# Coefficients placed per half chunk, query groups in their own buffers, four weight loads issued after the query stacks

## The edit

1. `place(c)` issues four DMAs for a chunk, two for each bank's three pairs. Those of bank n wait only until PE has finished bank n of chunk c - 2. Each buffer has one semaphore for each bank, and PE waits for bank 1's only before its fourth pair. DVE waits for both.
2. The input of the first decays, `dec_in`, is no longer multiplied out by DVE. ACT makes the eight columns by eight activations with a scale instead of by one. DVE copies only `u`, 64 columns in place of 128.
3. `coefficients(0)` stands ahead of `fraction(4)`. ACT's `negate_sines(2)` stands behind `phase_part(7)`; it stood behind `phase_part(5)`.
4. Each query group has its own `q_hi` and `q_lo`. The waits at t = 4 on ACT and DVE are gone.
5. Loads 12 and 13 are issued together with 14 and 15, behind the 12 stack DMAs of group 0.
6. To make room, `x_norm` shares the bytes of later tiles, `o_lo` those of `q_hi0`, `q_lo0`, and `h2_t` takes `q_hi1`, `q_lo1`.

```diff
             def place(c):
                 u = c % 2
-                k = CHUNKS[c][1]
-                if c >= 2:
-                    sp.wait_ge(positions_summed, 2 * (c - 1))
                 sp.wait_ge(coef_ready, 2 * c + 2)
-                for h in range(2):
-                    rows = slice(h * MODES, (h + 1) * MODES)
-                    sp.dma_start(gt[u][rows, h, :, 0:k, :]...,
-                                 dense[u][rows, :, 0:k, :, :]...).then_inc(coef_placed[u], 16)
+                for n in range(2):
+                    i0, i1 = n * BANK_J, min((n + 1) * BANK_J, CHUNKS[c][1])
+                    if c >= 2:
+                        sp.wait_ge(positions_summed, 2 * (c - 2) + n + 1)
+                    for h in range(2):
+                        rows = slice(h * MODES, (h + 1) * MODES)
+                        sp.dma_start(gt[u][rows, h, :, i0:i1, :]...,
+                                     dense[u][rows, :, i0:i1, :, :]...)\
+                            .then_inc(coef_placed[u][n], 16)
...
             for gg in range(GG):
-                if gg == 0:
-                    for n in range(KD + SLOTS, KD + SLOTS + 2):
-                        load_weight(n)
                 sp.wait_ge(query_high, REP * (gg + 1))
                 stack_queries(nc.sync, query_high_stacked, gg, 0, q_hi)
...
                 if gg == 0:
-                    for n in range(KD + SLOTS + 2, NW):
+                    for n in range(KD + SLOTS, NW):
                         load_weight(n)
...
-            act.wait_ge(dec_in_ready, 1)
-            a.activation(dec0, dec_in[:, :, :], ACT.Exp).then_inc(decay_ready, 1)
+            for l in range(L0):
+                ins = a.activation(dec0[:, :, l], sm["ar"], ACT.Exp, scale=float(l * L1))
+            ins.then_inc(decay_ready, 1)
...
-            phase_part(4)
-            phase_part(5)
             negate_sines(2)
-            phase_part(6)
-            phase_part(7)
+            for n in range(4, PHASE_PARTS):
+                phase_part(n)
             negate_sines(3)
...
                 act.wait_ge(query_summed, t + 1)
-                if t == REP:
-                    stacked_high(act, 0)
-                a.activation(q_hi[:, :, t % REP, :],
+                a.activation(q_hi[t // REP][:, :, t % REP, :],
...
-            k2 = ch.mark(v.tensor_copy(u_ar, small[:, 2:4, :]))
-            ch.wait(k2)
-            tt(dec_in[:, :, :], bcast(u_ar[:, 1, :], 2, L0), ..., ALU.mult).then_inc(dec_in_ready, 1)
+            ch.link(v.tensor_copy(u_first, s["u"]))
...
                 if c >= 2:
-                    dve.wait_ge(coef_placed[u], 32 * (c // 2))
+                    for placed in coef_placed[u]:
+                        dve.wait_ge(placed, 32 * (c // 2))
...
+            coefficients(0, 4)
             fraction(4)
-            coefficients(0, 5)
...
-                if t == REP:
-                    stacked_low(dve, 0)
-                tt(q_lo[:, :, t % REP, :], ...
+                tt(q_lo[t // REP][:, :, t % REP, :], ...
...
                 pe.wait_ge(e1_ready, 4 * c + 4)
-                pe.wait_ge(coef_placed[u], 32 * (c // 2 + 1))
...
                 for i in range(k):
+                    if i % BANK_J == 0:
+                        pe.wait_ge(coef_placed[u][i // BANK_J], 32 * (c // 2 + 1))
```

More of the change, by code:

```diff
@@ L138, in build @@
         e_imag = sb("e_imag", [P, NJ, L0], stack=ea)
-        dec_in, frac_first = (frac[n][:, :, :].rearrange("p a n -> p (a n)").rearrange("p (j l) -> p j l", l=L0)
-                              for n in (1, 2))
+        frac_first = frac[2][:, :, :].rearrange("p a n -> p (a n)").rearrange("p (j l) -> p j l", l=L0)
         steps_i = frac[0][:, :, :].rearrange("p a n -> p (a n)")[:, 0:NPH + NDEC].bitcast(I32)
@@ L151, in build @@
         eb = ExitStack()
-        kept = [("w_hi", [P, KD, D], F32R), ("w_lo", [P, KD, D], F32R), ("q_hi", [P, NB, REP, T], F32R),
-                ("q_lo", [P, NB, REP, T], F32R), ("k_stack", [P, NB, GG, GJ, T], F32R),
+        kept = [("w_hi", [P, KD, D], F32R), ("w_lo", [P, KD, D], F32R), ("q_hi0", [P, NB, REP, T], F32R),
+                ("q_lo0", [P, NB, REP, T], F32R), ("q_hi1", [P, NB, REP, T], F32R), ("q_lo1", [P, NB, REP, T], F32R),
+                ("k_stack", [P, NB, GG, GJ, T], F32R),
                 ("q_stack0", [P, NB, GJ, REP * T], F32R), ("kv_tok", [P, NB, 2, KVB, HD], F32),
@@ L156, in build @@
                 ("group_sel", [P, NG, P], F32R)]
-        w_hi, w_lo, q_hi, q_lo, k_stack, q_stack0, kv_tok, q_bf, k_bf, x_tok, group_sel = [sb(*k, stack=eb) for k in kept]
+        w_hi, w_lo, q_hi0, q_lo0, q_hi1, q_lo1, k_stack = [sb(*k, stack=eb) for k in kept[0:7]]
+        q_hi, q_lo = (q_hi0, q_hi1), (q_lo0, q_lo1)
+        en = ExitStack()
+        x_norm = sb("x_norm", [P, NB, D], stack=en)
+        en.close()
+        q_stack0, kv_tok, q_bf, k_bf, x_tok, group_sel = [sb(*k, stack=eb) for k in kept[7:]]
         xt_hi = sb("xt_hi", [P, KD, NT], F32R, stack=eb)
         xt_lo = sb("xt_lo", [P, KD, NT], F32R, stack=eb)
-        x_norm = sb("x_norm", [P, NB, D], stack=eb)
         bst = sb("bst", [P, NC, 12], stack=eb)
@@ L175, in build @@
         o_hi = [sb(f"o_hi{n}", [P, D], F32R, stack=ec) for n in range(NB)]
-        h2_t = [q[:, :, :, :].bitcast(F32).rearrange("p b r t -> p (b r) t") for q in (q_hi, q_lo)]
+        h2_t = [q[:, :, :, :].bitcast(F32).rearrange("p b r t -> p (b r) t") for q in (q_hi1, q_lo1)]
         row_max = sb("row_max", [P, GG, P // NH, NH], stack=ec)
@@ L182, in build @@
         sb("room", [P, 256], stack=ec)
+        o_lo = []
         for name, shape, dt in kept:
-            sb(name + "_place", shape, dt, stack=ec)
+            if name in ("q_hi0", "q_lo0"):
+                o_lo.append(sb(f"o_lo{len(o_lo)}", [P, D], F32R, stack=ec))
+            else:
+                sb(name + "_place", shape, dt, stack=ec)
         eq = ExitStack()
@@ L190, in build @@
         sb("h2_room", [P, NB * GJ * REP * T - NB * D], stack=ec)
-        o_lo = [sb(f"o_lo{n}", [P, D], F32R, stack=ec) for n in range(NB)]
         cst = sb("cst", [P, NB, 12], stack=ec)
@@ L214, in build @@
         grown, em2 = bank[1][:, 0:NJ], bank[1][:, NJ:2 * NJ]
-        u_ar = bank[6][:, 0:2 * NJ].rearrange("p (k j) -> p k j", k=2)
+        u_first = bank[6][:, 0:NJ]
         priv = {n: bank[2][:, k * NJ:(k + 1) * NJ]
@@ L245, in build @@
         run_begun = sem("run_begun")
-        coef_placed = [sem(f"coef_placed{n}") for n in range(2)]
+        coef_placed = [[sem(f"coef_placed{u}_{n}") for n in range(2)] for u in range(2)]
         sums_ready = sem("sums_ready")
```

19 lines of the change are left out of this document (7 added, 12 removed).

## The program it belongs to

```python
# 1. token mixer: a diagonal state-space kernel, used as the new activations h (16, 128, 1024)
dt  = exp(log_dt);  A = -exp(inv_A_real) + 1j * A_imag;  dtA = A * dt[:, None]
Cc  = B * x_complex * (exp(dtA) - 1) / A          # x (16, 128, 64, 2) is read as C
h   = 2 * einsum('chn,hnl->chl', Cc, exp(dtA[:, :, None] * arange(1024))).real
# 2. attention on layernorm(h): 32 query heads of width 32, 8 key/value groups, causal, T = 128
h   = h + attention(layernorm(h), Wq, Wkv, Wo) + bo
# 3. router on layernorm(h): softmax over 64 experts, top 8, weighted sum of expert biases
flat = layernorm(h);  h = h + flat * w_sum + w_dense @ expert_bias
```

## The kernel as it stood

| what | us |
|---|---|
| median of 2 runs | 204.95 (204.56 to 205.34) |
| the profiled execution, its own time | 204.51 |
| its span, slowest core (core 0) | 202.8 |
| spans of the 8 cores | 194.4 to 202.8 |

### One profiled run, no edit

How to read it: one execution, slowest core, us unless ns; L and a number is a source line. 1 busy time by engine, 2 the same in 40 slices (tenths; PEclk the granted TensorE clock), 3 DMA queues, 4 the chain that set the end, 5 groups by cost and what they waited for, 6 DMA issues and landing times.

```text
span 202.8 us, 3024 instructions; the slowest of 8 cores (194.4 to 202.8 us)
## 1 busy us (share of the span) xinstructions
PE 159.2 (79%) x1056; PEld 133.9 (66%) x1056; DVE 145.3 (72%) x316; ACT 96.7 (48%) x175; POOL 114.6 (57%) x106
## 2 busy tenths in 40 slices
PE   0083006698988978979999999859999799999983
PEld 0092006597987968969998998629553557688750
DVE  5999999993887324968447945084659898768884
ACT  4698879839873324927202533050651523112251
POOL 6999998539999800499914580062249525900000
PEclk9998555879999999999999999985999999999997
DMA  4989430617436520067772589920490000000005
GB/s 55 257 210 297 107 76 21 154 46 173 118 97 155 135 68 0 5 178 177 266 210 68 104 261 185 235 92 0 105 204 4 0 2 0 0 5 0 0 0 207
DMA packets 10943, 21.69 MB, mean 107 GB/s; under 512 B 3440, under 2 KB 4976, under 8 KB 10928
## 3 DMA queue, kind: packets, MB, share of 16 engines
q1 hardware_dynamic: 10928, 21.50, 42.1%
HBM read 11.08 MB, written 1.05 MB: 60 GB/s over the span
## 4 chain that ended last, share of the span: by engine, by line
PE 52%; DVE 16%; DMA 6%; POOL 5%; issue 4%; SPq 3%; ACT 1%; DVEq 0%; POOLq 0%; ACTq 0%
PE bank L1144 6%; PE bank L1145 6%; PE bank L1173 4%; DMA q_stack<-q_hi 4%; PE bank L1319 4%; PE bank L1320 4%; PE bank L1321 4%; PE bank L1165 3%; PE bank L1197 3%; PE bank L1199 3%; PE bank L1198 3%; SPq L348 2%; PE bank L1295 2%; PE bank L1277 2%; DMA gt<-dense 2%
## 5 line engine op out<-in xcount | busy, mean ns | idle before, releaser
L372 POOL TENSOR_TENSOR w_lo<-raw,w_hi 128x1024 fp32r<-128x1024 f32 x16 | 37.6, 2382 | 34.9 <-ACT w_hi L640 34.9
L1144 PE MATMUL bank<-gt,e_re 128*128 128x160 f32 x128 | 30.7, 324 | 21.3 <-DMA gt<-dense 17.0
L1144 PEld LDWEIGHTS bank<-gt,e_re 128*128 128x128 f32 x128 | 22.5, 206 | 22.5 <-issue 17.0
L1145 PE MATMUL bank<-gt,e_im 128*128 128x160 f32 x128 | 29.8, 317 | 0.0
L1145 PEld LDWEIGHTS bank<-gt,e_im 128*128 128x128 f32 x128 | 22.9, 207 | 0.0
L599 ACT ACTIVATE x_t<-bank 128x480 f32<-128x480 f32 (+1 forms) x22 | 13.8, 635 | 17.6 <-PE bank L1145 17.5
L1197 PE MATMUL bank<-xt_hi,w_hi 128*128 128x256 f32 x64 | 19.7, 308 | 0.0
L884 DVE BATCH_NORM_STATS2 bst<-bank 128x6 f32<-128x512 f32 x20 | 12.9, 689 | 9.2 <-PE bank L1165 8.8
L520 POOL TENSOR_SCALAR_AFFINE_SELECT p_t<-p_t 128x1024 f32<-128x1024 f32 x8 | 8.7, 1093 | 18.7 <-ACT p_t L692 18.7
L640 ACT ACTIVATE w_hi<-raw 128x1024 fp32r<-128x1024 f32 x16 | 16.6, 1055 | 5.3 <-DMA raw<-w_q 5.3
L1198 PE MATMUL bank<-xt_lo,w_hi 128*128 128x256 f32 x64 | 19.0, 297 | 0.0
(11 more groups left out here) (194 smaller groups left out, 404.9 us busy)
## 6 DMA issues: line engine op xcount, KB each, us to landing
gt<-dense SPq DMA_DIRECT2D x24, 240.0 KB, 3.6
raw<-w_q SPq DMA_DIRECT2D x8, 512.0 KB, 6.6
raw<-w_out SPq DMA_DIRECT2D x8, 512.0 KB, 7.2
q_stack<-q_hi SPq DMA_DIRECT2D x16, 128.0 KB, 3.6
q_stack<-q_lo SPq DMA_DIRECT2D x8, 128.0 KB, 3.3
out<-h SPq DMA_DIRECT2D x4, 256.0 KB, 2.1
c_all<-c_in SPq DMA_DIRECT2D x1, 640.0 KB, 7.0
wkv<-w_kv SPq DMA_DIRECT2D x1, 512.0 KB, 8.3
```

What stands on the lines that cost most here:

```text
L372: ops.tensor_tensor(w_lo[:, n % KD, :], raw[n % SLOTS][:, :], w_hi[:, n % KD, :].bitcast(F32), ALU.subtract)\
L1144: mm(dst, e1_re[c % E1_BUFS][:, i, :], gt[u][:, :, 0, i, :], start=True, stop=False)
L1145: ins = mm(dst, e1_im[c % E1_BUFS][:, i, :], gt[u][:, :, 1, i, :], start=False, stop=True)
```

## On the chip

Change in run time: -4.9%.

The kernel after takes 194.05 us (median of 11 runs, 193.54 to 195.0); the kernel before, run beside it, 204.56 us (10 runs). The ratio is 0.951, 95% interval 0.948 to 0.954: about 10 us faster. In some executions, of the kernel before and of variants, cores of one die show a lower granted clock and the time is 7 to 15 us longer; the ratios leave these out, the medians don't. Forecast were 192.8 us and a range of 190.2 to 197.0. The profiled execution took 194.02 us, its slowest core is core 2.

What follows compares the result with a forecast made beforehand. Bounds: PE's four placement stops in the chunk loop and core 0's stall on the group 0 stacks. Sum: 204.5 - 6.1 (loop) - 6.0 (stall) + 0.4 (loads) = 192.8 us; range 190.2 to 197.0.

Steps and rivals of the forecast that it cites:

- the stops on `gt`: Chunk loop: PE's four stops, ahead of chunks 3, 5, 7 and 9, wait for placement and go: minus 5.45 us.
- the stall at t = 4: Query stage: with own buffers for the groups, ACT no longer waits for group 0 stacks: minus 6.0 us.
- loads 12, 13 behind the stacks: Query stage: issued later, they land in 8.2 us and load 13's conversion ends late: plus 0.4 us.
- the halving alone would win only 0.3 of the landing: Placement in the loop: by the skill's formula, a 120 KB copy lands in 2.3 us, saving only 0.3.
- That by itself wins nothing: Start of the loop: chunk 0 starts 1.45 us sooner, but chunk 1 still waits for its own coefficients.
- Rival D: PE falls cold ahead of chunk 1 and again later; a third of two gains, 4.0 us, goes: 196.8 us; chance 0.07.
- Rival A: Loads 12 and 13 land in 12.9 us, ending 5.1 us late instead of 0.4: 197.5 us; chance 0.12.
- rival B: Loop keeps two thirds of the 5.45 us of stops, by slow small copies or POOL: 196.4 us; chance 0.14.
- rival C: Loop: SP's queue becomes the bound if issues cost twice 0.6 us: 207.1 us, slower than before; chance 0.03.
- an issue above 0.8: Sign of being wrong: a placement DMA issue in the loop takes more than 0.8 us; 0.6 was expected.
- the prediction's bound of 0.3: Sign of being right: no PE stop longer than 0.3 us between chunk 2 and the loop's end.
- The delay that was forecast: Loop start: moved `negate_sines(2)` makes POOL end chunk 2 at 37.2 rather than 34.8; PE wants it at 43.8.

Runs made afterwards that it cites:

- e9: Kernel after, but all four placement DMAs of a chunk wait for the whole of chunk c - 2; PE still waits for each bank by itself: 195.9 us.
- e12: Kernel after with `coefficients(0)` behind `fraction(4)` again: 192.84 us.
- e11: Kernel before with only the placement by banks; shared buffers, both waits, and loads 12 and 13 ahead of the stacks: 195.08 us.
- e2: Kernel after with the two waits at t = 4 put back; loads 12 and 13 stay behind the stacks: 193.89 us, ratio to before 0.948.
- e5: Kernel before with only loads 12 and 13 moved behind the group 0 stacks: 198.12 us, ratio to before 0.981.
- e3: Kernel after with only loads 12 and 13 ahead of the stacks again, no waits at t = 4: 193.35 us, ratio to before 0.945.
- e6: Kernel after with each placement cut in two again, eight DMAs of 60 KB for a chunk: 211.67 us, ratio to before 1.047.
- e4: Kernel after with the waits at t = 4 back and loads 12, 13 ahead of the stacks: 194.6, 197.72, 193.56 and 199.91 us in four runs.
- e10: Kernel after with coefficients and fractions in turn, ACT's order following, and loads 12 and 13 ahead of the stacks: 192.21 us.

## Looking back

### Why the prediction was right, and where it was wrong

The time falls in the range, 1.2 us above the forecast, on the mechanisms forecast: the stops on `gt` go and the stall at t = 4 goes. The sum against the profiled execution:

| term | forecast | measured, slowest core |
|---|---|---|
| loop end | 78.21 to 72.1, -6.1 | 78.21 to 72.74, -5.5 |
| stall of the stacks | -6.0 | 118.55 to 112.62, -5.9 |
| loads 12, 13 behind the stacks | +0.4 | 0.0 |
| last four matmuls | not counted | 1.98 to 3.06, +1.1 |
| time | 192.8 | 194.0 |

**Stops on `gt`: the size near, the reason half wrong.** The prediction took 2.7 us for the landing of a half and wrote that "the gain here comes from the earlier start". It landed in 2.3, and e9 gives 3.7 of 5.1 us to the smaller copies with PE's wait for each half. The step that failed is the sentence that the halving alone would win only 0.3 of the landing: it weighed an estimate for 120 KB against the row of 160 KB, not the halves against the wholes that they replace, 3.3 us. By the Trainium skill, "DMA: Bandwidth & Descriptors", section "Anatomy of one DMA", 2.0 us plus bytes over 436 GB/s, a fit for DMAs issued by GpSimd, estimates 2.3 us for 120 KB and 2.6 for 240 KB. The trace agrees on the first and measured 3.3 to 3.6 for the second; by the page, halving would save 0.3, by the rows it saved 1.0.

**The start: two errors that cancelled.** Chunk 1 started at 37.74 rather than 38.45, as the copy landed sooner. It took 6.09 us, not the 5.35 allowed, and chunk 2 came at 43.83 (forecast 43.8). "That by itself wins nothing", with 0.35 us taken for a cold chunk 1, sized `coefficients(0)` ahead of `fraction(4)` too low: it costs. e12 without it starts the work behind the loop some 2.1 us sooner (median of the cores 70.35 against 72.4) and is 1.2 us faster, and e11, which never had it, is at 70.9. Before, that median is 76.8: placement by banks took 5.9 us off it, more than the 5.45 forecast, and the earlier start gave some 1.5 back. Rival D, a PE that falls cold in the gap ahead of chunk 1, was given 0.07; it did happen here, for about 2 us, on top of a loop that the smaller copies had made faster than forecast. That longer idle time and low clock go together is seen in e12 against after; that the idle time alone decides isn't: on core 0 before, chunk 1 took 5.01 us behind only 1.87 of idle. And core 0 is an exception among the cores of before: from 37.5 to 44 us its granted clock is 0.74, that of the other seven 0.94 to 1.00. The forecast took its cold chunk from this core and found it cheap, while in the kernel after all eight cores have one.

**The stall: size right, credit misplaced.** 5.9 us against 6.04. It did reach PE by the maxima, as the prediction said; PE, core 0 of before:

```profile
133.44 0.39 PE L1236 MATMUL bank<-above_bf,ident_bf 128*128 128x512 bf16 x1 [2.55 <-DVE row_max L967]
```

A second such wait of 0.80 us follows, so 3.4 us are idle time of PE and the rest is the lower granted clock behind it (0.58 from 137 to 143 us). The prediction put the gain down to the own buffers and charged the loads' move 0.4. e2 and e5 show that the loads' new place does it alone, e3 that the buffers do it alone. Load 12, issued at 120.35, was there at 126.30, 5.9 us and not the 8.2 assumed; ACT's wait for it ended 5 us ahead of `q_hi` of t = 7. Rival A (12.9 us to land) fell with it; rival B, a loop that keeps two thirds of its stops, fell with the one stop of 0.27 us.

**The last four matmuls** were not in the sum. They take 1.98 to 3.78 us from core to core in one execution of the kernel after, by their granted clock, and no run shows what sets it. With all cores level within 3 us a core with a long one is more often the slowest; that is argued, not shown.

**SP and POOL.** The median issue stayed at 0.6 and rival C needed twice as many (e6). But the prediction also called an issue above 0.8 a sign of being wrong, and every core has one. The issues of the placement on core 2, then on core 6 of after (ns, minimum, median, maximum):

```profile
L420 SPq DMA_DIRECT2D gt<-dense x44: 590/607/1544, 25.7 to 68.0; - x44
L420 SPq DMA_DIRECT2D gt<-dense x44: 590/607/2647, 25.6 to 67.3; - x44
```

The longest is 1.0 to 2.6 us, on seven of the eight cores between 57 and 62 us, while chunk 8 is placed, and the only stops of PE from chunk 2 on stand at that chunk: 0.25 to 0.30 us on cores 2, 3 and 7, and 0.70 on core 6, which breaks the prediction's bound of 0.3. These are the four cores whose slowest half chunk landed in 4.3 to 4.7 us; on the others it landed in 3.2 to 3.9. For core 6 the profile names POOL, but POOL had ended its products for chunk 8 at 61.3 and PE went on at 63.12. It isn't rival C, since one issue in 44 is that long; what lengthens it is open, and four cores of before have one of 1.3 to 1.6 us too. POOL has little left, though: on core 2 it works without a gap from 44.16 us to the end of its last product at 68.7. `dec_in` was forecast to be worth nothing, and no run undoes it alone; where DVE waits for `c_all` it is for 0.45 to 0.99 us instead of 0.39. One statement on the change was a misreading: `negate_sines(2)` was not moved behind `phase_part(7)`; it stands ahead of `phase_part(4)`, earlier than before. POOL's timeline, core 2 of after, shows it, the fourth product of chunk 3 and then the first of chunk 4:

```profile
37.28 1.01 POOL L501 TENSOR_TENSOR e_im<-sin_neg,dec 128x384 f32<-128x384 f32 x1
44.16 0.96 POOL L496 TENSOR_TENSOR e_re<-cos_t,dec 128x384 f32<-128x384 f32 x1 [5.88 <-PE bank L1144]
```

POOL has no delay in chunk 2, it even ends chunk 3 early, at 38.3. The delay that was forecast had no share in the sum, so no number fell with it.

**Left open.** Why the stacks land late on some cores only, and less often where the loop is shorter (e4: 194 to 200 us from run to run; e11: 3.3 us on one core), isn't explained by any run. Only what it needs is known: loads issued right ahead, and an engine that waits for the stacks. Nor is it known what sets the granted clock in chunk 1, in the last four matmuls, and in the 109 to 124 us of e10.

### What to carry to other kernels

Before buying buffers to shed a wait on small transfers, look at what large ones are issued just ahead of them: moving two loads behind the stacks removed the same stall as the double buffers. In a double-buffered loop count end of use + issue + landing against one turn of the consumer; here 4.0 against 3.27 became 3.0 by halving the copy and waiting for each half by itself, but a further halving made the issuing queue the bound, so count issues x 0.64 us as well. Starting a consumer early wins nothing if its second step can't follow, and can lose the clock.

### What the hardware showed that was not expected

- Issue time on SP does not shrink with the transfer: 0.6 us for 240, 120 and 60 KB. By the Trainium skill, "DMA: Bandwidth & Descriptors", section "Issuing engines are not separate DMA queues", a sequencer's time to start a DMA is usually small relative to the DMA. In e6 it is 0.6 against 2.0 us of landing, under a third, so the trace agrees only loosely; and 88 of them on one queue cost 17.6 us against the kernel after.
- The same 112.62 us of stage two and three, to 0.05 us, on most cores, on different chips and with different orders of the loads. Each deviation above 0.1 us that was looked at was a wait or a lower granted clock.
- In one execution of one program the same eight stack copies, issued within 0.6 us of each other on two cores, were there for ACT at 117.42 and at 123.15 (e11).
- A PE that never idles was granted 0.81 of its clock on the four cores of one die for 15 us, and 0.93 to 0.94 on the other (e10).
